# A new instruction order on all engines of a two-stage kernel's second loop, and a feature map's scale moved from the cube into the quotient

**Profiler page.** The page is one execution under the profiler, slowest core; times in us unless marked ns, Lnnn a source line. Parts: engine busy times, 40 slices in busy tenths (PEclk is TensorE's granted clock), DMA queues, the critical chain, the costliest instruction groups (busy, mean ns, idle before and its releaser), DMA issues. The chain is left out here.

```text
span 2230.2 us, 41590 instructions
## 1 busy us (share of the span) xinstructions
PE 1871.8 (84%) x14324; PEld 1256.8 (56%) x14355; DVE 1590.7 (71%) x2945; ACT 1480.0 (66%) x3431; POOL 1210.8 (54%) x1300
## 2 busy tenths in 40 slices
PE   4998999999899899898898855478888888988874
PEld 2665555565565465565565512356676767666652
DVE  3458777867768768677677784557878787888873
ACT  2568878878878778778778764124666565656654
POOL 1435546555545545556555532246777677777751
PEclk8999999999999999999999977678989898989975
DMA  7321121211112121121120110100000000000000
GB/s 186 116 89 62 60 73 50 77 62 60 60 62 78 53 69 60 53 69 62 60 69 22 43 43 10 52 8 7 15 10 12 12 12 12 12 12 12 10 9 10
DMA packets 48370, 103.20 MB, mean 46 GB/s; under 512 B 6384, under 2 KB 25072, under 8 KB 43376
## 3 DMA queue, kind: packets, MB, share of 16 engines
q1 hardware_dynamic: 48240, 101.57, 14.4%
HBM read 93.03 MB, written 8.52 MB: 46 GB/s over the span
## 5 line engine op out<-in xcount | busy, mean ns | idle before, releaser
L862 POOL TENSOR_TENSOR kcube<-kcube,ksq 128x512 f32<-128x512 f32 x128 | 179.0, 1399 | 463.7 <-ACT ksq L719 463.7
L697 ACT ACTIVATE abuf<-delta,cols 128x496 f32<-128x496 f32 x512 | 339.7, 702 | 30.6 <-DVE gP L944 14.4
L872 POOL TENSOR_TENSOR yac<-yac,gP 128x1024 f32<-128x1024 f32 x128 | 302.5, 2363 | 11.5 <-ACT gP L706 10.4
L944 DVE TENSOR_TENSOR_SCAN gP<-abuf,ps_s 128x512 f32<-128x512 f32 x256 | 293.5, 1197 | 0.6 <-POOL yac L872 0.6
L524 PE MATMUL ps_kv<-kcube,cx 128*128 128x256 f32 x1024 | 245.5, 383 | 32.1 <-ACT Gs L745 29.2
L944 DVE TENSOR_TENSOR_SCAN gL<-abuf,ps_s 128x512 f32<-128x512 f32 x192 | 223.3, 1207 | 57.3 <-ACT abuf L697 57.3
L512 PE MATMUL ps_kv<-w_k,cT 128*128 128x256 f32 x1024 | 263.4, 401 | 0.0
L570 PE MATMUL ps_t<-gL,diag 128*128 128x512 f32 x384 | 195.0, 633 | 54.3 <-DVE gL L944 49.0
L524 PEld LDWEIGHTS ps_kv<-kcube,cx 128*128 128x128 f32 x1024 | 190.8, 191 | 78.2 <-issue 50.8
L512 PEld LDWEIGHTS ps_kv<-w_k,cT 128*128 128x128 f32 x1024 | 189.4, 195 | 51.9 <-issue 30.1
L583 PE MATMUL ps_kv<-hT,w_pT 128*128 128x512 f32 x384 | 187.0, 610 | 19.1 <-ACT delta L770 14.6
(11 more groups left out here) (312 smaller groups left out, 4255.7 us busy)
## 6 DMA issues: line engine op xcount, KB each, us to landing
cT<-in_h_ctxT SPq DMA_DIRECT2D x32, 1028.0 KB, 4.9
cx<-in_ctx SPq DMA_DIRECT2D x32, 1024.0 KB, 5.4
xT<-in_h_xT SPq DMA_DIRECT2D x8, 512.0 KB, 3.9
xcur<-in_x SPq DMA_DIRECT2D x32, 128.0 KB, 2.0
x_mid<-xb SPq DMA_DIRECT2D x16, 256.0 KB, 2.2
x_c<-x_mid SPq DMA_DIRECT2D x32, 128.0 KB, 2.0
out<-y SPq DMA_DIRECT2D x32, 128.0 KB, 1.7
kv_all<-vleft SPq DMA_DIRECT2D x8, 256.0 KB, 10.7
```

Source lines behind the costliest of these rows:

```text
L697: act.activation(abuf[q % 2][:, i, :].rearrange("p (b t) -> p b t", t=T)[:, :, 1:T], delta[J % 2][:, :].rearrange("p (b t) -> p b t", t=T) ...
L862: pool.tensor_tensor(t[:, :, :], t[:, :, :], ksq[:, :, :], ALU.mult).then_inc(S["k3_ready"], 1)
L872: pool.tensor_tensor(yac[:, :, :], yac[:, :, :], pool_home(q)[:, :, :], ALU.add).then_inc(S["pacc_done"], 1)
L944: dve.tensor_tensor_scan(dst[:, i, :], abuf[q % 2][:, i, :], ps_u[:, :], 0.0, ALU.mult, ALU.add).then_inc(S["scan_done"], 1)
```

**Starting point.**

| | us |
|---|---|
| median of 3 runs | 2232.66 (2227.91 to 2236.93) |
| the profiled execution, its own time | 2231.95 |
| its span in the profile | 2230.2 |
| PE busy over the span | 1871.8 (84%) |
| DVE busy | 1590.7 (71%) |
| ACT busy | 1480.0 (66%) |
| POOL busy | 1210.8 (54%) |

**Reference program.**

```python
# c: h = LN(x) @ sign(W_fc).T ; h = LN(gelu(h)) ; x3 = x + h @ sign(W_proj).T
# d: linear cross attention with a focused feature map
def _focused_feature_map(x, scale):
    x = jax.nn.relu(x) + EPS
    x = x / scale
    x_norm = jnp.linalg.norm(x, axis=-1, keepdims=True)
    xp = x ** FOCUS                       # FOCUS = 3
    return xp / jnp.linalg.norm(xp, axis=-1, keepdims=True) * x_norm
z = 1.0 / (jnp.einsum('bhic,bhc->bhi', q, k.sum(axis=2)) + EPS)
kv = jnp.einsum('bhjc,bhjd->bhcd', k, v)
x = jnp.einsum('bhic,bhcd->bhid', q, kv) * z[..., None]
# e: x5 = x4 + softmax attention of 16 heads over 32 tokens, keys and values from a 64 wide latent
# f: out = x5 + two ternary-weight layers with rmsnorm and 8 bit rounding of the activations
```

**Patch.** In stage d the scaling of the cube by VectorE is gone. TensorE turns the unscaled cube. ScalarE's two sums change columns, so that one GpSimd power gives norm(xp) and 1 / norm(x), and GpSimd multiplies the two to d_is = 1 / s. VectorE's denominator becomes den + EPS * d_is.

```diff
+    per = {"c_gT": 2, "e_qlT": 2, "d_blk": 2, "c_gelu": 2, "f_pre": 2, "c_in": 16, "f_out": 16}
+    def after(eng, name, g):
+        if not isinstance(g, int) or 0 <= g < NG:
+            eng.wait_ge(S[name], (g + 1) * per.get(name, 1))
...
     def pe_body(pe, s):
-        if d2 is not None:
-            pe.wait_ge(S["d_qf"], d2 + 1)
+        g = s[2]
+        if g is not None:
+            after(pe, "d_k3", g)
             turn(ps_d, qcube[:, :], DC, ident[:, :]).then_inc(S["d_qturn"], 1)
...
     def act_body(act, s):
+            after(act, "d_kf", g)
+            act.activation(ksq[:, :], kq[:, :], ACT.Square, accum_out=sm["s26"][:, 1:2]).then_inc(S["d_s2"], 1)
...
+            after(act, "d_k3", g)
+            act.activation(ksq[:, :], qcube[:, :], ACT.Square, accum_out=sm["s26"][:, 0:1]).then_inc(S["d_s6"], 1)
...
     def pool_body(pool, s):
+            after(pool, "d_s6", g)
+            pool.tensor_tensor(sm["rr"][:, :], sm["s26"][:, :], roots[:, 3:5], ALU.pow).then_inc(S["d_r"], 1)
...
+            after(pool, "d_r", g)
+            after(pool, "d_dz", g - 1)
+            pool.tensor_tensor(sm["d_is"][:, :], sm["rr"][:, 0:1], sm["rr"][:, 1:2], ALU.mult).then_inc(S["d_qf"], 1)
...
     def dve_body(dve, s):
-            dve.wait_ge(S["d_r"], d2 + 1)
-            dve.tensor_scalar(qcube[:, :], qcube[:, :], sm["rr"][:, 0:1], sm["rr"][:, 1:2], ALU.mult, ALU.mult).then_inc(S["d_qf"], 1)
...
-            dve.wait_ge(S["d_num"], d2 + 1)
-            dve.tensor_scalar(halves(dz[:, :]), halves(ps_d[:, 0:DC * (P + HH)])[:, :, P:P + HH], K_EPS, None, ALU.add).then_inc(S["d_dz"], 1)
+            after(dve, "d_num", g)
+            after(dve, "d_qf", g)
+            dve.scalar_tensor_tensor(out=halves(dz[:, :]), in0=sm["d_is"][:, 0:1].unsqueeze(1).broadcast_to([P, DC, HH]), scalar=K_EPS,
+                                     in1=halves(ps_d[:, 0:DC * (P + HH)])[:, :, P:P + HH], op0=ALU.mult, op1=ALU.add).then_inc(S["d_dz"], 1)
```

More of the change, by code:

```diff
@@ L1350, in turn @@
             return last
-        if d2 is not None:
-            pe.wait_ge(S["d_qf"], d2 + 1)
-            turn(ps_d, qcube[:, :], DC, ident[:, :]).then_inc(S["d_qturn"], 1)
-        if e2 is not None:
-            pe.wait_ge(S["e_pT"], e2 + 1)
+        g = s[0]
+        if g is not None:
+            after(pe, "c_h", g)
+            after(pe, "x3", g - 2)
+            turn(ps_c1, hc[:, :], DC, ident[:, :]).then_inc(S["c_turn"], 1)
+        g = s[6]
+        if g is not None:
+            after(pe, "f_qT", g)
+            after(pe, "f_y", g - 1)
+            for hh in range(2):
+                for dc in range(DC):
+                    last = pe.matmul(fb[:, hh, :], fqT[:, dc, :], W["w1T"][:, dc, hh * 512:(hh + 1) * 512],
+                                     start=(dc == 0), stop=(dc == 1))
+            last.then_inc(S["f_fc"], 1)
@@ new lines, in pe_body @@
+        g = s[5]
+        if g is not None:
+            after(pe, "e_oT", g)
+            for dc in range(DC):
+                last = pe.matmul(ps_e2[:, D:2 * D], oTe[:, dc, :], W["wo"][:, dc, :], start=(dc == 0), stop=(dc == 1))
+            last.then_inc(S["e_wo"], 1)
+        g = s[4]
+        if g is not None:
+            after(pe, "e_km", g)
+            after(pe, "e_kmd", g)
+            after(pe, "e_v", g)
+            for c in range(DC):
+                for b in range(GB):
+                    last = pe.matmul(ps_e1[b * T:(b + 1) * T, c * D:(c + 1) * D], qTe[:, c, b * T:(b + 1) * T],
+                                     kTm[:, c, b, :, :].rearrange("p h k -> p (h k)"), start=True, stop=True)
+            last.then_inc(S["e_sc"], 1)
@@ new lines, in pe_body @@
+        g = s[0]
+        if g is not None:
+            after(pe, "c_hT", g)
+            after(pe, "c_gT", g - 1)
+            for hh in range(2):
+                for k, hT in enumerate((hc_hi, hc_lo)):
+                    for dc in range(DC):
+                        last = pe.matmul(ps_cf[:, hh, :], hT[:, dc, :], W["fcT"][:, dc, hh * 512:(hh + 1) * 512],
+                                         start=(dc == 0 and k == 0), stop=(dc == 1 and k == 1))
+            last.then_inc(S["c_fc"], 1)
@@ new lines, in pe_body @@
+        g = s[1]
+        if g is not None:
+            after(pe, "c_gT", g)
+            after(pe, "c_hT", g + 1)
+            for f in range(FC):
+                last = pe.matmul(ps_c1[:, 0:D], gT[:, f, :], W["pjT"][:, f, :], start=(f == 0), stop=(f == FC - 1))
+            last.then_inc(S["c_proj"], 1)
+        g = s[2]
+        if g is not None:
+            after(pe, "d_k3", g)
+            turn(ps_d, qcube[:, :], DC, ident[:, :]).then_inc(S["d_qturn"], 1)
+        g = s[3]
+        if g is not None:
+            after(pe, "e_h", g)
+            turn(ps_e1, he[:, :], DC, ident[:, :]).then_inc(S["e_turn"], 1)
@@ L1356, in pe_body @@
+        g = s[4]
+        if g is not None:
+            after(pe, "e_pT", g)
             apart(pe)
-            pe.wait_ge(S["e_v"], e2 + 1)
+            after(pe, "e_v", g)
             apart(pe)
@@ L1371, in pe_body @@
             last.then_inc(S["d_num"], 1)
[L1372 to L1381, removed]
+        g = s[3]
+        if g is not None:
+            after(pe, "e_hT", g)
             for cc in range(DC):
@@ L1388, in pe_body @@
             last.then_inc(S["e_ql"], 1)
[L1389 to L1399, removed]
+        g = s[0]
+        if g is not None:
+            after(pe, "c_gn", g)
+            for hh in range(2):
+                last = turn(ps_cf[:, hh, :], gn[:, hh * 512:(hh + 1) * 512], 4, ident[:, :])
+            last.then_inc(S["c_gturn"], 1)
+        g = s[6]
+        if g is not None:
+            after(pe, "f_hq", g)
             turn(b16(fb[:, 0, :], HF), hqb[:, :], FC, W["identb"][:, :]).then_inc(S["f_hturn"], 1)
-        if e1 is not None:
-            pe.wait_ge(S["e_qlT"], 2 * (e1 + 1))
+        g = s[3]
+        if g is not None:
+            after(pe, "e_qlT", g)
             for cc in range(DC):
@@ L1405, in pe_body @@
             pe.matmul(ps_e1[:, D:2 * D], latT[:, :], W["upv"][:, :], start=True, stop=True).then_inc(S["e_kvp"], 1)
-        if d1 is not None:
-            pe.wait_ge(S["d_hT"], d1 + 1)
+        g = s[1]
+        if g is not None:
+            after(pe, "d_h", g)
+            after(pe, "d_t", g - 1)
+            after(pe, "d_z", g - 1)
+            turn(ps_d, hd[:, :], DC, ident[:, :]).then_inc(S["d_turn"], 1)
+        g = s[4]
+        if g is not None:
+            after(pe, "e_o", g)
+            turn(ps_e2, o_e[:, :], DC, ident[:, :]).then_inc(S["e_oturn"], 1)
+        g = s[5]
+        if g is not None:
+            after(pe, "f_q", g)
+            after(pe, "f_hT", g - 1)
+            turn(b16(fb[:, 0, :], D), fqb[:, :], DC, W["identb"][:, :]).then_inc(S["f_turn"], 1)
+        g = s[6]
+        if g is not None:
+            after(pe, "f_hT", g)
+            for f in range(FC):
+                last = pe.matmul(fb[:, 1, 0:D], hqT[:, f, :], W["w2T"][:, f, :], start=(f == 0), stop=(f == FC - 1))
+            last.then_inc(S["f_proj"], 1)
+        g = s[1]
+        if g is not None:
+            after(pe, "d_hT", g)
             for dc in range(DC):
@@ L1410, in pe_body @@
             last.then_inc(S["d_q"], 1)
[L1411 to L1430, removed]
@@ L1449, in pe_body @@
[L1449 to L1472, removed]
+    def act_body(act, s):
+        g = s[0]
+        if g is not None:
+            after(act, "c_turn", g)
+            after(act, "c_fc", g - 1)
+            act.activation(hc_hi[:, :, :], halves(ps_c1[:, 0:D]), ACT.Copy).then_inc(S["c_hi"], 1)
+        g = s[4]
+        if g is not None:
+            after(act, "e_kvp", g)
+            after(act, "e_av", g - 1)
+            act.activation(v_e[:, :, 0:HD], heads(ps_e1[:, D:2 * D]), ACT.Copy).then_inc(S["e_v"], 1)
+        g = s[2]
+        if g is not None:
+            after(act, "d_kf", g)
+            act.activation(ksq[:, :], kq[:, :], ACT.Square, accum_out=sm["s26"][:, 1:2]).then_inc(S["d_s2"], 1)
+        g = s[6]
+        if g is not None:
+            after(act, "f_pre", g)
+            after(act, "f_hqd", g - 1)
+            act.activation(hf[:, :], hp[:, :], ACT.Gelu).then_inc(S["f_h"], 1)
+        g = s[2]
+        if g is not None:
+            after(act, "d_k3", g)
+            act.activation(ksq[:, :], qcube[:, :], ACT.Square, accum_out=sm["s26"][:, 0:1]).then_inc(S["d_s6"], 1)
+        g = s[0]
+        if g is not None:
+            after(act, "c_fc", g)
+            after(act, "c_gn", g - 1)
+            for hh in range(2):
+                act.activation(ga[:, hh * 512:(hh + 1) * 512], ps_cf[:, hh, :], ACT.Gelu).then_inc(S["c_gelu"], 1)
+        g = s[4]
+        if g is not None:
+            after(act, "e_smx", g)
+            after(act, "e_pT", g - 1)
+            act.activation(pe_s[:, :, :], sc_s[:, :, :], ACT.Exp).then_inc(S["e_ex"], 1)
+        g = s[6]
+        if g is not None:
+            after(act, "f_h", g)
```

(166 more changed lines are left out.)

426 lines of the change are left out of this document (165 added, 261 removed).

**Forecast.** The second loop's body was taken as bound by TensorE and VectorE waiting for each other across fixed orders. Waits of 0.89 and most of 0.80 us, less 0.2, save 1.5 us over 30 bodies: 45 us less, 2187 us, range 2140 to 2242.

**After the run.** Run time went down by 5.1%.

The changed kernel takes 2119.73 us (median of 4 runs, 2111.12 to 2122.87), the kernel before 2231.97 in the same comparison: a ratio of 0.9489, 95% interval 0.9459 to 0.9518.

The account below looks back on a forecast made before the run.

Parts of the forecast that it names:

- the term of 1.5 us a body: Second loop: two TensorE waits, 1.7 us together, go, less 0.2 for new small waits; a body falls from 22.2 to 20.7.
- two waits of TensorE: Second loop: the 0.89 us wait for the scaled cube goes, and most of the 0.80 for the attention's normalised input.
- 0.2 for new ones: Second loop: 0.2 us a body taken off for new small waits, as VectorE's roots and mask hang on other engines.
- TensorE's busy time: Second loop: 19.5 to 19.8 us a body, 88 to 89% busy; the predicted body was to stay above it.
- 20.7 us: The predicted time of a second-loop body, after 1.5 us less than 22.2.
- three waits for GpSimd and ScalarE: Second loop: VectorE stops for GpSimd's roots and ScalarE's copy of the keys, 1.0, 0.95 and 0.85 us a body.
- Direction: Whole kernel: faster at chance 0.70, within 0.5% at 0.11, slower at 0.19.
- The quotient was given 0.9 us a body: Stage d: TensorE turns the cube once GpSimd has made it, so the wait of 0.89 us a body goes.
- The number of bodies: 24 looped bodies and about six bodies' worth from partly filled ones at both ends make 30, saving 45 us.
- The way to a slower time: GpSimd's and ScalarE's results come later, VectorE is held, TensorE gets two new 1 us waits: about 2248 us; slower 0.19.

**Why the prediction was right in direction and wrong in size.**

The main cause of the 112 us is the new order of all engines taken as a whole. With the order alone and the cube still scaled by VectorE the kernel took 2121.73 us, against 2119.73 with both and 2232 before; with the quotient alone in the old order it took 2215.52. A body of the loop fell from 22.41 to 18.99 us.

- **The step that failed: the term of 1.5 us a body.** It was 3.42. The prediction made it of two waits of TensorE, for the scaled cube and for the attention's normalised input (0.89 and 0.80 us), less 0.2 for new ones. As a forecast of TensorE's idle time that was near: it fell from 2.5 to 1.3 us a body. Two things were put at nothing: TensorE's busy time, held fixed, fell by 2.2 us, and VectorE's idle time, left in place, fell by 2.9. These are two accounts of the same 3.42 us and do not add.
- **TensorE's busy time is not a floor.** The prediction held its 20.7 us up against 19.5 to 19.8 us of busy time. A body now takes 18.99, with TensorE busy for 17.7. The old time held work at half clock: two groups of 8 matmuls a body took 413 and 377 ns each and take 285 and 288 now, 1.2 us a body, and before them the clock had fallen to its lower level behind a sparse stretch. The granted clock of 0.90 stood in the trace of the kernel before.
- **VectorE's waits did not stay.** The prediction noted its three waits for GpSimd and ScalarE, 1.0, 0.95 and 0.85 us, and counted nothing for them. With a fourth of 0.7 they were 3.4 us a body; in the new order the three largest make 0.7. VectorE went from 79 to 82% busy to 92%, with almost the same work, 18.0 us a body before and 17.5 after.
- **The clock is a share, not the whole cause.** With three useless matmuls a body in TensorE's two waits the old order had the full clock from 1600 us on, and its own matmuls were as short as in the new order, yet it took 2216.83 us: a body 0.8 us shorter, net of the useless matmuls. The other 2.6 us separate it from the new order at the same clock. In the new order an added wait of TensorE, for a sum of VectorE that it doesn't need, cost 32 us, and 6 us with useless matmuls in it: there the clock weighs more.
- **Direction: right, and in part by luck.** The two waits of TensorE are gone in the profile after. But the wait for the cube was to go because of the quotient, and the order alone takes it away too: with the cube still scaled by VectorE, TensorE's matmuls waited for it once in 26 bodies.
- **The quotient was given 0.9 us a body.** In the old order it brought 0.8 (22.41 to 21.60), near the wait that it removed, though not by that alone: the clock rose to 0.97 or 0.98, and two other waits of TensorE grew from 0.8 and 0.4 us to 1.2 each. In the new order it is worth nothing that can be measured.
- **The number of bodies: about right.** It took 30 bodies' worth for 24 looped ones and the ends. Measured, 110.7 us of span at 3.42 a body are 32.
- **The way to a slower time, two new waits of about 1 us on TensorE, happened in part.** TensorE has one new wait of 0.6 us a body and one that grew from 0.4 to 0.7, but VectorE wasn't held.
- **No single part of the order that was tried carries the gain.** Undoing only the early normalisation of the attention's input cost 134 us (2253.38); doing only it cost 46 us against the quotient alone (2262.05). With the rounding of the last stage's hidden layer earlier too the kernel took 2204.59, and with one addition of GpSimd moved behind its roots 2181.22, though the same move without those two had gained nothing (2220.26 against 2215.52). Four versions that went on from there all took longer, 2192 to 2259 us, one of them with TensorE's whole new order (2208.47). So 51 of the 112 us were reached step by step. How the other 61 divide among the parts stays open: of the two explanations that were tried, one closed circle of waits through the engines and several such circles that add up, each forecast times that were missed. What is shown is that the parts don't add up: the same move gained or lost with what stood around it.

**What to carry to other kernels.**

Busy time at a granted clock below 1 is no floor: split it by the clock before it bounds a forecast. In a loop in which every engine works in a fixed order, look at the idle time of all busy engines, not of the busiest alone, and judge a new order as a whole: here single moves mostly carried the wait to another place. Before a wait of TensorE is accepted, look at the clock behind it: useless matmuls in the wait can be cheaper than nothing.

**What the runs showed of the hardware.**

- Work added made the kernel faster, twice. Three useless matmuls a body took the old kernel from 2233 to 2217 us, with the granted clock rising from between 0.87 and 0.92 to 1.00. The same number took the new one with an added wait from 2152 to 2126 us, with the clock rising from between 0.91 and 0.92 to 1.00.
- VectorE's normalisation of 128x256 took 0.41 us with GpSimd idle. When it began 0.07 us after a product of GpSimd, it took as long as that product and a little more: 0.70 us beside one of 0.62 (128x256), 2.00 us beside one of 1.92 (128x1024), and it ended 0.15 us after it both times. The Trainium skill, "SBUF — State Buffer", section "Who interferes with whom", has the two engines share a pair of ports under an exclusive lock. The trace agrees that VectorE was held until GpSimd had ended, though not that all of its own 0.41 us came after.
- An input tile with a single buffer turned a later addition on GpSimd into a later refill and 0.7 us a body of waiting on VectorE, in a kernel that was 15 us slower for that one move.
